# Gathered expert rows that carry the residual x, in a four-block attention and mixture-of-experts kernel

### What does this kernel compute?

```python
def _L0_ffn_ref(x, Wr, W1, W2):
    ...
        flat = x.reshape(-1, D)
        logits = flat @ Wr
        top_vals, top_idx = jax.lax.top_k(logits, TOP_K)
        weights = jax.nn.softmax(top_vals, axis=-1)
        top1 = top_idx[:, 0]
        w_top1 = weights[:, 0]
        h = jax.nn.gelu(jnp.einsum('td,edh->teh', flat, W1), approximate=False)
        y = jnp.einsum('teh,ehd->ted', h, W2)
        y_sel = jnp.take_along_axis(y, top1[:, None, None], axis=1)[:, 0, :]
        out = (w_top1[:, None] * y_sel).reshape(B, S, D)
        return out

# the block of layer 3 (that of layer 1 likewise, with two experts and biases):
        ...
        gate = jax.nn.softmax(jnp.where(mask, score, -jnp.inf), axis=-1)
        out = jnp.zeros_like(xf)
        for e in range(N_EXPERTS):
            h = jax.nn.relu(xf @ W1[e] + b1[e])
            y = h @ W2[e] + b2[e]
            out = out + gate[:, e:e + 1] * y
        return out.reshape(Bb, Ss, D)

x = x + _L0_ffn_ref(_layernorm(x, axis=-1), ...)
x = x + _L1_ffn_ref(_layernorm(x, axis=-1), ...)
...
x = x + _L3_ffn_ref(_layernorm(x, axis=-1), ...)
```

### Which lines change?

A row of `d_xn` grows from 130 to 258 elements: behind the normalised row and its gates it carries the row of x. The x part is stored from the normalisation part of the three routed blocks, ahead of the fetch of the small weights on the same queue, and the block waits for it; the normalised part is stored from the routing part, as before, now into rows with gaps. The gather brings the whole row. In the loop ScalarE copies the x part into `x_kept` (one copy a tile; in the blocks of two choices it is scaled by 1 for a first choice and by 0 for a second), and VectorE's last operation of a tile adds it. After the loop the block of one choice loads its results directly into x, and the others add the two results with one VectorE operation a quarter; GpSimd adds nothing.

```diff
@@ -29,6 +29,7 @@
 YROWS = 2 * T + 80 * P
 XROW = 144
 GROW = D + 2
+DROW = GROW + D
 
 
 class Kernel:
@@ -109,14 +110,15 @@
                 load(sp, rows, c)
             sp.wait_ge(loaded[NC - 1], 16)
             sp.dma_start(k.ctxT[:], k.dram["ctxT"]).then_inc(k.ctx_loaded, 16)
-            sp.wait_ge(padded, 16)
+            sp.wait_ge(padded, 32)
 
         @block.scalar
         def _(act):
             for c in range(1, NC, 2):
                 load(act, rows, c)
             act.wait_ge(filled, 1)
-            act.dma_start(k.d_xn[T:T + P, :], k.zeros[:, 0:GROW]).then_inc(padded, 16)
+            act.dma_start(k.d_xn[T:T + P, 0:GROW], k.zeros[:, 0:GROW]).then_inc(padded, 16)
+            act.dma_start(k.d_xn[T:T + P, GROW:], k.zeros[:, 0:D]).then_inc(padded, 16)
             k.load_root_table()
 
         @block.vector
@@ -149,7 +151,7 @@
 
 
 class Weights:
-
+    CARRIES_X = False
 
     def __init__(self, k, st, tag):
         self.k, self.st, self.tag = k, st, tag
@@ -186,6 +188,7 @@
 
 
 class Top1Weights(Weights):
+    CARRIES_X = True
     TOTAL = 16
 
     def allocate(self):
@@ -506,6 +511,7 @@
         mv = st.enter_context(nc.sbuf_tensor(f"ln_mv{n}", [P, NT, 3], F32))
         rstd = st.enter_context(nc.sbuf_tensor(f"ln_rstd{n}", [P, NT, 3], F32))
         steps, root_done, scaled, turned = [k.sem(f"ln_{s}{n}") for s in ("steps", "root_done", "scale_ready", "turned")]
+        x_stored = k.sem(f"ln_x_stored{n}")
         normed = {who: k.sem(f"ln_normed_{who}{n}") for who in ("act", "dve", "pool")}
         copied = {who: k.sem(f"ln_copied_{who}{n}") for who in ("act", "dve")}
         mean, var, root, factor, shift = mv[:, :, 0], rstd[:, :, 0], rstd[:, :, 1], rstd[:, :, 2], mv[:, :, 2]
@@ -551,7 +557,11 @@
 
             @block.sync
             def _(sp):
+                if w.CARRIES_X:
+                    sp.dma_start(k.d_xn[0:T, GROW:].rearrange("(p j) d -> p j d", p=P), k.x[:]).then_inc(x_stored, 16)
                 w.fetch(sp)
+                if w.CARRIES_X:
+                    sp.wait_ge(x_stored, 16)
 
             @block.gpsimd
             def _(pool):
@@ -827,7 +837,7 @@
     GR = 8
     NOTOKEN = (127 + 7) * P
     lg = m.lg
-    m.second = sb("second", [P, m.cols])
+    m.second, m.first = sb("second", [P, m.cols]), sb("first", [P, m.cols])
     m.src = sb("src", [P, m.cols], I32)
     m.dst = sb("dst", [P, m.cols], I32)
     m.expert = sb("expert", [1, m.cols], I32)
@@ -951,6 +961,7 @@
                 step(TS(tile_i[:], ti[:], 7, None, ALU.arith_shift_right))
                 step(TS(ti[:], tile_i[:], NT - 1, None, ALU.bitwise_and))
                 step(TS(m.second[:], tile_i[:], float(NT), None, ALU.is_ge))
+                step(TS(m.first[:], tile_i[:], float(NT), None, ALU.is_lt))
                 step(nc.vector.scalar_tensor_tensor(out=pp[:], in0=part_i[:], scalar=float(2 * NT), in1=tile_i[:], op0=ALU.mult, op1=ALU.add))
                 step(TT(jj[:], padrow[:], f1[:], ALU.mult))
                 step(TT(m.dst[:], jj[:], pp[:], ALU.add))
@@ -976,7 +987,7 @@
                 act.wait_ge(steps, count_any(m))
                 nc.scalar.activation(gate[:, 1, :], mx[:, 3, :], ACT.Exp).then_inc(exd, 1)
                 act.wait_ge(gates_made, 1)
-                act.dma_start(k.d_xn[0:T, :].rearrange("(p j) d -> p j d", p=P), k.xn_rows[:]).then_inc(xst, 16)
+                act.dma_start(k.d_xn[0:T, 0:GROW].rearrange("(p j) d -> p j d", p=P), k.xn_rows[:]).then_inc(xst, 16)
                 if beside is not None:
                     beside.scalar_rest(act)
 
@@ -1012,14 +1023,15 @@
 
     nc, tag = k.nc, m.tag
     N = m.tiles
-    RX, RT, AHEAD = 4, 4, 6
+    RX, RT, RK, AHEAD = 4, 4, 8, 6
     I = m.cols // RX
     LAST = N - (I - 1) * RX
     BT, BH, BY = (k.bank[0], k.bank[1]), (k.bank[2], k.bank[3]), (k.bank[4], k.bank[5])
     with ExitStack() as st:
         def sb(name, shape, dt=F32):
             return st.enter_context(nc.sbuf_tensor(f"{tag}_{name}", shape, dt))
-        xs = sb("xs", [P, RX, GROW])
+        xs = sb("xs", [P, RX, DROW])
+        x_kept = sb("x_kept", [P, RK, D])
         slot_gate = sb("slot_gate", [P, RX])
         xsT = sb("xsT", [P, RT, P])
         w1e = sb("w1e", [P, RT, FF])
@@ -1029,13 +1041,13 @@
         y_sum = sb("y_sum", [P, RT, D]) if m.b2 is not None else None
         gathered = [k.sem(f"{tag}_gathered{u}") for u in range(RX)]
         scattered = [k.sem(f"{tag}_scattered{u}") for u in range(RT)]
-        x_turned, x_copied, w_copied, up, biased, activated, down, y_ready, gate_kept, y_summed = [k.sem(f"{tag}_{s}") for s in (
-            "x_turned", "x_copied", "w_copied", "up_done", "biased", "activated", "down_done", "y_ready", "gate_kept", "y_summed")]
+        x_turned, x_copied, w_copied, up, biased, activated, down, y_ready, gate_kept, y_summed, kept = [k.sem(f"{tag}_{s}") for s in (
+            "x_turned", "x_copied", "w_copied", "up_done", "biased", "activated", "down_done", "y_ready", "gate_kept", "y_summed", "x_kept")]
         up_read = activated if m.b1 is None else biased
         PARTS, TP = 4, NT // 4
         back = [[k.sem(f"{tag}_y_back{c}{q}") for q in range(PARTS)] for c in range(m.choices)]
-        second, whole, pool_added, stored = [k.sem(f"{tag}_{s}") for s in ("second_added", "first_added", "first_added_by_pool", "out_stored")]
-        results = [w[:].rearrange("p (j d) -> p j d", j=NT) for w in (m.w1, m.w2)]
+        added, stored = [k.sem(f"{tag}_{s}") for s in ("results_added", "out_stored")]
+        results = [w[:].rearrange("p (j d) -> p j d", j=NT) for w in (m.w1, m.w2)] if m.choices == 2 else [k.x]
 
         def tiles(q):
             return slice(q * TP, (q + 1) * TP)
@@ -1050,15 +1062,6 @@
 
             return n < N
 
-        def add(eng, c, q):
-
-            wait(eng, back[c][q], 16)
-            sum_ = flat(k.x[:, tiles(q), :])
-            return eng.tensor_tensor(sum_, flat(results[c][:, tiles(q), :]), sum_, ALU.add)
-
-        def wait_whole(eng, q):
-
-            eng.wait_ge((whole, pool_added)[q % 2], q // 2 + 1)
         with nc.Block() as block:
             @block.sync
             def _(sp):
@@ -1071,7 +1074,7 @@
                         sp.dma_start(results[c][:, tiles(q), :], rows[:, c, tiles(q), :]).then_inc(back[c][q], 16)
                 if out is not None:
                     for q in range(PARTS):
-                        wait_whole(sp, q)
+                        sp.wait_ge(added, q + 1)
                         sp.dma_start(out[:, tiles(q), :], k.x[:, tiles(q), :]).then_inc(stored, 16)
                     sp.wait_ge(stored, 16 * PARTS)
 
@@ -1087,17 +1090,15 @@
                 for n in range(AHEAD):
                     wait(pool, x_turned, n - RX + 1)
                     wait(pool, gate_kept, n - RX + 1)
+                    wait(pool, kept, n - RX + 1)
                     gather(n, n)
                 for n in range(N):
                     if n + AHEAD < N:
                         wait(pool, gate_kept, n + AHEAD - RX + 1)
+                        wait(pool, kept, n + AHEAD - RX + 1)
                         gather(n + AHEAD, n + AHEAD)
                     pool.wait_ge(y_ready, n + 1)
                     scatter(n, n)
-                for q in range(1, PARTS, 2):
-                    if m.choices == 2:
-                        pool.wait_ge(second, q + 1)
-                    add(nc.gpsimd, 0, q).then_inc(pool_added, 1)
 
             @block.tensor
             def _(pe):
@@ -1156,6 +1157,16 @@
                     wait(act, up, n - RT + 1)
                     nc.scalar.copy(xsT[:, u % RT, :], BT[u % 2][:, 0:P]).then_inc(x_copied, 1)
 
+                def keep_x(n, u):
+
+                    act.wait_ge(x_turned, n + 1)
+                    wait(act, y_ready, n - RK + 1)
+                    row, at = xs[:, u % RX, GROW:], x_kept[:, n % RK, :]
+                    if m.choices == 1:
+                        nc.scalar.copy(at, row).then_inc(kept, 1)
+                    else:
+                        nc.scalar.activation(at, row, ACT.Copy, scale=m.first[:, n:n + 1]).then_inc(kept, 1)
+
                 def activate(n, u):
                     wait(act, down, n - RT + 1)
                     if m.b1 is None:
@@ -1174,17 +1185,22 @@
                         if exists(n + 2):
                             activate(n + 2, u + 2)
                         if exists(n + 4):
+                            keep_x(n + 4, u + 4)
                             copy_w(n + 4, u + 4)
                 copy_w(0, 0)
                 copy_x(0, 0)
+                keep_x(0, 0)
                 copy_w(1, 1)
                 copy_x(1, 1)
+                keep_x(1, 1)
                 activate(0, 0)
                 copy_w(2, 2)
                 copy_x(2, 2)
+                keep_x(2, 2)
                 activate(1, 1)
                 copy_w(3, 3)
                 copy_x(3, 3)
+                keep_x(3, 3)
                 groups(body)
                 if out is None:
```

(26 more changed lines are left out.)

### Where does the old version spend its time?

How to read it: one execution, slowest core, us unless ns; L and a number is a source line. 1 busy time by engine, 2 the same in 40 slices (tenths; PEclk the granted TensorE clock), 3 DMA queues, 4 the chain that set the end, 5 groups by cost and what they waited for, 6 DMA issues and landing times. The chain is left out here.

```text
span 1614.9 us, 28801 instructions
## 1 busy us (share of the span) xinstructions
PE 1164.8 (72%) x8571; PEld 903.3 (56%) x8571; DVE 850.7 (53%) x2348; ACT 599.1 (37%) x1153; POOL 809.0 (50%) x908
## 2 busy tenths in 40 slices
PE   4548745992776787726776889896999775787773
PEld 3437643782466776714443555553888534676772
DVE  4551136557734444379884553336899526443344
ACT  2224426342344444424421323224455541444441
POOL 7136646565145565542544777863444101565553
PEclk8769977996789998868997999997999995899897
DMA  3041127000511111120304445531000023111115
GB/s 111 2 174 44 44 78 114 1 0 8 171 33 39 42 42 41 39 110 11 98 1 106 95 82 111 112 53 54 1 0 0 8 71 112 42 42 41 42 42 174
DMA packets 87404, 96.48 MB, mean 60 GB/s; under 512 B 19509, under 2 KB 66742, under 8 KB 86774
## 3 DMA queue, kind: packets, MB, share of 16 engines
q1 hardware_dynamic: 61430, 54.59, 11.6%
q0 software_dynamic: 22848, 32.85, 9.5%
q10 hardware_dynamic: 3008, 7.57, 1.2%
HBM read 65.71 MB, written 29.26 MB: 59 GB/s over the span
## 5 line engine op out<-in xcount | busy, mean ns | idle before, releaser
L1117 PE MATMUL psum<-f_xsT,f_w1e 128*128 128x128 f32 x1448 | 231.2, 310 | 93.2 <-ACT f_w1e L1152 59.7
L1085 POOL DMA_INDIRECT d_y<-f_y,f_dst x181 | 178.3, 985 | 186.5 <-DVE f_y L1231 148.9
L1117 PEld LDWEIGHTS psum<-f_xsT,f_w1e 128*128 128x128 f32 x1448 | 204.4, 218 | 112.9 <-ACT f_w1e L1152 65.8
L1081 POOL DMA_INDIRECT f_xs<-d_xn,f_src x181 | 175.3, 969 | 139.9 <-POOLq L863 85.7
L1125 PE MATMUL psum<-f_w,f_hT 128*128 x1448 | 219.3, 300 | 4.9 <-ACT f_hT L1167 3.3
L1125 PEld LDWEIGHTS psum<-f_w,f_hT 128*128 128x128 f32 x1448 | 196.0, 210 | 11.4 <-issue 6.5
L1200 DVE TENSOR_TENSOR f_hpre<-psum,f_b 128x512 f32<-128x512 f32 x142 | 98.3, 692 | 180.8 <-issue 66.2
L571 PE MATMUL psum<-ident,xn 128*128 128x128 f32 x256 | 48.9, 367 | 133.7 <-DVE xn L544 133.4
L1167 ACT ACTIVATE f_hT<-f_hpre 128x512 f32<-128x512 f32 x142 | 89.5, 630 | 137.4 <-DVE f_hpre L1200 99.8
L1152 ACT COPY f_w1e<-f_w 128x512 f32 x181 | 111.8, 618 | 54.8 <-PEq L863 29.3
L2424 POOL DMA_INDIRECT d_acc<-f_y,f_token x64 | 100.8, 1575 | 44.6 <-DVE f_y L2753 27.0
(11 more groups left out here) (464 smaller groups left out, 2355.2 us busy)
## 6 DMA issues: line engine op xcount, KB each, us to landing
f_w<-d_y SPq DMA_DIRECT2D x20, 512.0 KB, 7.8
d_xn<-xn ACTq DMA_DIRECT2D x3, 2080.0 KB, 11.2
f_w<-in_L_ffn_W SPq DMA_DIRECT2D x2, 2048.0 KB, 8.4
a_v<-in_ctx SPq DMA_DIRECT2D x4, 1024.0 KB, 8.7
f_wg<-in_WgT SPq DMA_DIRECT2D x16, 256.0 KB
f_wu<-in_WuT SPq DMA_DIRECT2D x16, 256.0 KB
f_wd<-in_WdT SPq DMA_DIRECT2D x16, 256.0 KB
f_xs<-d_xn,f_src POOLq DMA_INDIRECT x181
```

Of the source, the lines that this page charges most:

```text
L1081: nc.gpsimd.indirect_dma_start(xs[:, u % RX, :], None, k.d_xn, bass.IndirectOffsetOnAxis(m.src[:, n:n + 1], 0)).then_inc(gathered[u % RX], 16)
L1085: nc.gpsimd.indirect_dma_start(k.d_y, bass.IndirectOffsetOnAxis(m.dst[:, n:n + 1], 0), y[:, u % RT, :], None).then_inc(scattered[u % RT], 16)
L1117: last = nc.tensor.matmul(BH[u % 2][:, s * P:(s + 1) * P], w1e[:, u % RT, s * P:(s + 1) * P], xsT[:, u % RT, :], start=True, stop=True)
```

### What were the times without the change?

| what | value |
|---|---|
| time, median of 3 runs | 1623.11 us (1620.08 to 1626.11) |
| the profiled execution's own time | 1616.7 us |
| its span, first to last instruction | 1614.9 us |
| mean granted TensorE clock | 0.866 |
| TensorE busy | 1164.8 us (72%) |
| VectorE busy | 850.7 us (53%) |
| GpSimd busy | 809.0 us (50%) |
| ScalarE busy | 599.1 us (37%) |

### What did the forecast say?

The prediction took each loop of tiles to be bound by a chain through several engines, not one. It summed -7 us at the ends, +18 in the loops and +1 for the store to +12, so 1635 us, range 1614 to 1664.

### Did it help?

Change in run time: +1.0%.

The changed kernel took 1639.66 us in the median of 10 runs (1631.64 to 1644.06), the kernel before 1623.61 us in 10 runs of the same comparison (1614.38 to 1627.47). The ratio is 1.0102, with a 95% interval of 1.0079 to 1.0125, so 12.8 to 20.3 us slower.

What follows compares the result with a forecast made beforehand.

Steps and rivals of the forecast that it cites:

- The step that failed: Loops of tiles: ScalarE's added copy and the wider gather, mostly hidden, cost 0.1 us a tile, 18 us over 181 tiles.
- The strongest way to the other side: Loops hide copy and gather, ends give 7 to 9 us: about 1614 us; chance of over 0.5% faster 0.13.
- The second step that failed: Normalisation of the routed blocks: the store of x overlaps it and delays the small weights, 1 us in sum.
- The ends: Ends of the three loops of tiles: removing GpSimd's last additions saves 7 us in sum, all on the path.
- The last block: End of the last block: one addition a quarter, behind the last load, takes 3 us off.
- The second block: End of the second block: losing GpSimd's additions saves about 1.5 us, as statistics keep VectorE busy anyway.
- The first: End of the first block: its additions go altogether, saving about 2.5 us.

### Why the prediction came out right, though two of its steps did not

The change made the kernel slower by 16 us (1639.66 against 1623.61 us; 12.8 to 20.3). The forecast was 1635 us, 12 us slower, in a range of 1614 to 1664 us. Direction and size hold, but by two errors that cancelled: that the size came out near is luck, and the cause is another than the forecast named. The range was wide enough to hold no change at all.

**The main cause.** In each routed block the 2 MB of x are stored to memory at the start of the normalisation, and the small router weights are fetched behind that store on the same queue. They arrive too late: TensorE waits 5.9 us for them in the last block and 5.2 us in the second, and in the first it stands 4.2 us at the end of the normalisation part, where 1.0 us had been. From the normalisation to the routing, in their fronts, the three blocks take 99.9 and 101.7 us in two traces of the changed kernel and 82.2 and 82.3 in two of the kernel before, 18.6 us more. With the weights fetched ahead of the store, and the wait for the store put at the end of the routing part, these stretches took 82.3 us again and the kernel 1616.35 us, ratio 0.9976 (0.9948 to 1.0003). With the wait moved alone and the order kept, nothing came back: ratio 1.0127. So it is the order, and in the run with the wait moved the data show it: the store was issued at 65.40 us and landed 14.4 us later, and TensorE went on with the weights at 80.02 us. Whether a fetch on another queue, behind the store in time but not in its queue, would be late as well was not tried. The Trainium skill, page "DMA: Bandwidth & Descriptors", section "Queues, rings and completion order", says that each transfer engine consumes the descriptors of a ring in order; that run agrees, as its 4 KB of router weights came 5.1 us too late though nothing waited for the store ahead of them.

TensorE's three stands are 12.4 us longer together (15.3 us against 0.98 in each block before), and its busy time in the three stretches rose by 6.2 us. A part of the latter is its clock after the wait. The logits' 16 multiplications in the first block, TensorE's timeline before (PEq is its own sequencer):

```profile
76.94 1.92 PE L1269 MATMUL psum<-xnT,f_wr 128*32 128x512 f32 x16 [0.98 <-PEq L513]
```

and after:

```profile
78.32 3.64 PE L1289 MATMUL psum<-xnT,f_wr 128*32 128x512 f32 x16 [4.20 <-PEq L519]
```

They take 1.72 us longer behind the longer idle time. The mean granted clock was 1.00 before, the level of 2.4 GHz, from the logits to the end of their part (76.0 to 80.9 us of the span), and 0.57 in the same part after (78.3 to 84.4 us), for the most part the level of 1.2 GHz. It fell while the engine stood idle: 1.00 from 74.2 to 76.0 us, 0.64 to 78.3, and 0.50 in the first 3.7 us of multiplications. The Trainium skill, page "TensorE: Matmul & The Clock Gate", section "What's actually happening", lists an idle engine at 1.2 GHz, and these rows agree.

**The step that failed: "I count a good third of the copy and a few hundredths for the gather, 0.1 us a tile, 18 us over 181".** The loops took 594.3 and 596.2 us in the two traces of the kernel before, and 592.2 to 603.9 us, 596.7 in the mean, in the five traces that have the copy, the addition and the wide gather: 1.4 us more, within their spread. Nothing there is near 18 us. The copy was even dearer than forecast in the two blocks of two choices, where it scales as well. ScalarE's copies in the changed kernel, read by their line, with the shortest, median and longest in ns and with those who waited for them:

```profile
L1168 ACT ACTIVATE f_x_kept<-f_xs,f_first x142: 384/385/404, 461.9 to 1605.9; 128x128 f32<-128x128 f32 x142
...
who waited for it (us, times):
  POOL f_xs L1084: 8.5, 6
  POOL d_y L1088: 6.9, 11
```

That is 0.385 us where 0.263 was counted, and still few waited for it. VectorE's addition, which the sum put at nothing, was not free either: in these blocks its last operation of a tile took 0.352 us where it had taken 0.287. TensorE's wait for the weights' copy in the last loop was 18.7 us against 21.4 before. A copy ahead of the one that is waited for now and then is not paid for in every tile: ScalarE had the idle time in between. The strongest way to the other side, that copy and gather fit in idle time, was nearly right on the loops; a kernel without the store of x in these blocks, but with all of that, took as long as the kernel before, ratio 1.0000 (0.9971 to 1.0030).

**The second step that failed: the store "overlaps the normalisation; it delays the small weights a little, 1 us in sum".** It came to 18.6 us. The delay was seen, but it was sized as if a small fetch took its turn beside a large store. The profile before has prices from which the danger could have been seen: the like store of 2080 KB takes 11.2 us, and the first logits are multiplied 10.5 us after the normalisation begins, so a fetch that lands only behind such a store is some 0.7 us late in each block. The store of x then took 14.1 us, in pieces of 512 bytes, and not 11.2, and TensorE stood for 4 to 6 us. The sync engine's timeline before, in the routing part of the second block, even has the like case, a load of 16 KB issued behind two loads of weights of 2 MB each:

```profile
415.90 1.40 SPq L868 DMA_DIRECT2D f_w<-in_L_ffn_w  x2
417.35 10.76 SPq L868 DMA_DIRECT2D f_b_rows<-in_L_ffn_b  x1
```

Its issue took 10.76 us. From the routing to the first gather, where the store with gaps lands after 19.2 us in place of 11.2, it is another 1.5 us (97.3 in the mean of the two traces against 95.8), which the sum left out.

**The ends: 7 us forecast, 9.5 measured** (54.2 us against 63.7, in the means of two traces each), but spread otherwise. The last block gives 0.3 us and not 3. Its last addition does end 2 us earlier, but the loads of results and the stores of the output then last: from the first load to the end it took 20.7 us before and 20.5 after, with a DMA share between 0.86 and 0.92 throughout. The second block gives 1.8 us as forecast at 1.5. The first gives 7.4 us and not 2.5. VectorE there, before:

```profile
230.20 1.23 DVE L1057 TENSOR_TENSOR x<-f_w,x 128x1024 f32<-128x1024 f32 x1 [7.05 <-DMA f_w<-d_y]
231.46 1.64 DVE L89 BATCH_NORM_STATS2 stats<-x 128x6 f32<-128x128 f32 x8
233.02 1.95 DVE L1057 TENSOR_TENSOR x<-f_w,x 128x1024 f32<-128x1024 f32 x1
234.89 4.72 DVE L89 BATCH_NORM_STATS2 stats<-x 128x6 f32<-128x128 f32 x24
245.05 0.22 DVE L518 TENSOR_TENSOR ln_mv<-stats 128x32 f32<-128x32 f32 x1 [5.44 <-PEq L61]
```

and after:

```profile
237.11 6.28 DVE L90 BATCH_NORM_STATS2 stats<-x 128x6 f32<-128x128 f32 x32 [6.99 <-DMA x<-d_y]
244.46 0.22 DVE L524 TENSOR_TENSOR ln_mv<-stats 128x32 f32<-128x32 f32 x1 [1.07 <-PEq L62]
```

VectorE's two additions account for about 3 us. The other 4.4 are idle time between the last statistics and the next block, 5.44 us before and 1.07 after. In both traces of the kernel before, and in the one with the stores alone, this end lasts 19.9 to 20.1 us, and in all five without the additions 12.4 to 12.7, so the gain belongs to the way the results are taken up, with the additions left out; how the additions held up the stage's end was not tried.

In sum: 18.6 at the fronts, 1.5 behind them, 9.5 back at the ends, and the loops between 1.4 (five traces) and 5.3 us (the two of the changed kernel), so 12 to 16 us against 16 measured. The forecast had 1, nothing, 7 back and 18. What the loops cost is known only to some microseconds. The kernel with the weights fetched first has its fronts back and its ends shortened; by its stages it should be 7 us faster than before, and its executions were 3.4 us faster (by 8.4 at most). The kernel without the store should be about 6 us faster, with the 2 us that its own filling of the rows cost counted in, and its executions took the same time, within 5 us. So a few microseconds more may lie in the loops or elsewhere, and where was not found.

### What carries over to other kernels?

A transfer that is off the path can still be in front of one that is on it: before a large store goes on a queue, look at what is issued behind it and when that is first used. Moving the wait for the store does not help where the order stays; fetching the few kilobytes first cost nothing here. An operation added to an engine that is idle for much of a loop should be charged by how often it ends a wait there, and not by a share of its length in each turn.

### What did the runs show of the hardware?

- Behind the store of x, of 512 bytes a row and 2 MB in all, the next issue on the same queue took 7.0 to 7.6 us (twelve cases in four traces), where the same issue with nothing large ahead of it took 0.35 to 0.38 us.
- Fetches issued behind that store served TensorE only when the store had landed: in the run with the wait moved it landed at 79.8 us and TensorE went on at 80.02.
- The same bytes of the normalised rows landed after 11.2 us as one contiguous block in memory and after 19.2 to 20.2 us (medians of three stores in a trace) as 520-byte pieces in rows of 1032 bytes.
- Rows of 1032 bytes in place of 520 in the gathers of 181 tiles did not lengthen the loops by more than their spread: 590.3 us with the wide gather alone, against 594.3 and 596.2.
- A block of unchanged code, 344 us long, took between 343.9 and 355.6 us in eight traces. Its mean granted clock was 0.93 in the shortest and 0.90 in the longest. One pair of traces would have charged 11.7 us of that to the change.
